# Batch 3's tail in another order: most of the residual early, router exponential ahead of the evictions, score products in halves, all late gating on ScalarE

## The edit

Only batch 3's tail changes.

- VectorE: the last four old_sums move. Three go ahead of the last head pair's output, with the residual of heads 0 to 13 (reciprocal, two products, addition) between them; heads 14 and 15 follow as small operations. The last old sum goes behind the layer norm's work. The score products and their sums are made in two halves of two position blocks each, the first as soon as two of four evictions are there.
- ScalarE: an exponential of one column, whose result is not read, goes behind the normalization, the router's exponential ahead of the four query-key-value evictions. All eight experts' gating is done there, two blocks ahead of the scores' exponential and two behind it. VectorE's share of the gating (four experts a block) is gone.
- TensorE waits for ScalarE alone before the sums over the experts.

```diff
@@ -105,6 +105,7 @@
 
         x = sb("x", [P, T, D])
         eps_col = sb("eps_col", [P, 1])
+        exp_try = sb("exp_try", [P, 1])
         xn = sb("xn", [P, T, D])
         xnT = sb("xnT", [P, NB * L])
         stats = sb("stats", [P, T, 6])
@@ -791,12 +792,10 @@
                 k = TPB * b + i
                 act.wait_ge(S["gate"], b + 1)
                 act.wait_ge(S["moed"], 2 * k + 2)
-                room = late_moe[i][:, L:] if b == NB - 1 else gated
-                if b < NB - 1:
-                    act.wait_ge(S["moe_part"], k)
+                act.wait_ge(S["moe_part"], k)
                 for e in range(MOE_DVE, E_CNT):
                     at = (e - MOE_DVE) * D
-                    ins = act.activation(room[:, at:at + D], src[:, at:at + D], ACT.Copy, scale=gate[:, i, e:e + 1])
+                    ins = act.activation(gated[:, at:at + D], src[:, at:at + D], ACT.Copy, scale=gate[:, i, e:e + 1])
                 ins.then_inc(S["gated"], 1)
 
             def moe_tanh(b):
@@ -870,16 +869,31 @@
                 act.wait_ge(S["offset"], NB)
                 act.activation(xn[:, t, :], x[:, t, :], ACT.Identity, scale=rstd[:, t:t + 1],
                                bias=offset[:, t:t + 1]).then_inc(S["xn3_a"], 1)
+            act.activation(exp_try[:, :], eps_col[:, :], ACT.Exp)
             xn_out(last, B(4))
+            router_exp(last)
             act.wait_ge(window_out[1], 16 * PAIRS // 2)
             for i in range(TPB):
                 act.wait_ge(S["qkvd"], TPB * last + i + 1)
                 act.activation(l1[:, last, i, :], B(QKV3[i])[:, 0:3 * D], ACT.Copy).then_inc(S["qkvb"], 1)
-            router_exp(last)
+
+            def late_experts(i):
+
+                act.wait_ge(S["gate"], NB)
+                for half in range(2):
+                    act.wait_ge(S["moed"], 2 * (TPB * last + i) + half + 1)
+                    for e in range(MOE_DVE):
+                        at = half * MOE_DVE + e
+                        ins = act.activation(late_moe[i][:, at * D:(at + 1) * D], B(MOE3[i][half])[:, e * D:(e + 1) * D],
+                                             ACT.Copy, scale=gate[:, i, at:at + 1])
+                ins.then_inc(S["gated"], 1)
+
+            for i in range(2):
+                late_experts(i)
             act.wait_ge(S["pmax"], 1)
             act.activation(sc, sc, ACT.Exp, scale=SCALE).then_inc(S["pexp"], 1)
-            for i in range(TPB):
-                gate_experts(last, i, B(MOE3[i][1]))
+            for i in range(2, TPB):
+                late_experts(i)
 
             def attnT_out(i):
 
@@ -1173,18 +1187,46 @@
                         old_sums(old_slot(n, i) - 1)
 
             last = NB - 1
+            fh, oh = heads(batch(ffn, last)), batch(o_all, last)
+
+            def over(lo, hi):
+
+                dve.wait_ge(S["o_evac"], (NB * H - H + hi) // GROUP)
+                return mark(dve.reciprocal(den[:, :, lo:hi], oh[:, :, lo:hi, DH]))
+
+            def divided(lo, hi, dens):
+
+                after(dens)
+                return mark(dve.tensor_tensor(fh[:, :, lo:hi], fh[:, :, lo:hi],
+                                              den[:, :, lo:hi].unsqueeze(3).to_broadcast([P, TPB, hi - lo, DH]), ALU.mult))
+
+            def gated_out(lo, hi, ready):
+
+                after(ready)
+                return mark(dve.tensor_tensor(fh[:, :, lo:hi], fh[:, :, lo:hi], oh[:, :, lo:hi, 0:DH], ALU.mult))
+
+            def added(lo, hi, ready):
+
+                after(ready)
+                xl, fl = batch(x, last)[:, :, lo * DH:hi * DH], batch(ffn, last)[:, :, lo * DH:hi * DH]
+                return mark(dve.scalar_tensor_tensor(out=xl, in0=fl, scalar=DEQ ** 3 / 4, in1=xl, op0=ALU.mult, op1=ALU.add))
+
+            early = H - GROUP
+            old_sums(IN_HEADS - 1)
+            d = over(0, early)
+            old_sums(IN_HEADS)
+            d = divided(0, early, d)
+            old_sums(IN_HEADS + 1)
+            d = gated_out(0, early, d)
+            d = added(0, early, d)
             outputs(PAIRS // 2 - 1)
-            denominators(last)
-            f = heads(batch(ffn, last))
-            dve.wait_ge(S["den"], NB)
-            link(dve.tensor_tensor(f, f, den.unsqueeze(3).to_broadcast([P, TPB, H, DH]), ALU.mult))
-            link(dve.tensor_tensor(f, f, batch(o_all, last)[:, :, :, 0:DH], ALU.mult))
-            summed = result0(last, 0, TPB)
-            spread = spreads(last, 0, TPB, summed)
+            d = over(early, H)
+            d = divided(early, H, d)
+            d = gated_out(early, H, d)
+            d = added(early, H, d)
+            spread = spreads(last, 0, TPB, d)
             after(variances(last, 0, TPB, spread))
             dve.sem_inc(S["x2_ready"], 1)
-            for p in range(IN_HEADS - 1, OLD):
-                old_sums(p)
             norm_factors(last)
             for i in range(2, TPB):
                 t = TPB * last + i
@@ -1192,46 +1234,32 @@
                 dve.tensor_scalar(xn[:, t, :], x[:, t, :], rstd[:, t:t + 1], offset[:, t:t + 1],
                                   ALU.mult, ALU.add).then_inc(S["xn3_v"], 1)
             moe_gate(last - 1)
+            old_sums(OLD - 1)
             ranked = router_max(last)
             router_gate(last, ranked)
-            dve.wait_ge(S["qkvb"], T)
-            q3 = l1[:, last, :, 0:D].unsqueeze(1).to_broadcast([P, NB, TPB, D])
-            k3 = l1[:, last, :, D:2 * D].unsqueeze(1).to_broadcast([P, last, TPB, D])
-            a = mark(dve.tensor_tensor(dots[:, last], q3, l1[:, :, :, D:2 * D], ALU.mult))
-            b = mark(dve.tensor_tensor(dots[:, 0:last, last], l1[:, 0:last, :, 0:D], k3, ALU.mult))
-            after(a)
-            dve.tensor_reduce(sc[:, last].rearrange("p m x -> p (m x)"),
-                              dots[:, last].rearrange("p m i (h d) -> p (m i h) d", d=DH), AX.X, ALU.add)\
-                .then_inc(S["dots_sum"], 1)
-            after(b)
-            for n in range(last):
-                dve.tensor_reduce(sc[:, n, last, :], dots[:, n, last].rearrange("p i (h d) -> p (i h) d", d=DH),
+            for half in range(2):
+                t, h = slice(2 * half, 2 * half + 2), slice(2 * half * H, (2 * half + 2) * H)
+                dve.wait_ge(S["qkvb"], T - TPB + 2 * half + 2)
+                q3 = l1[:, last, t, 0:D].unsqueeze(1).to_broadcast([P, NB, 2, D])
+                k3 = l1[:, last, t, D:2 * D].unsqueeze(1).to_broadcast([P, last, 2, D])
+                a = mark(dve.tensor_tensor(dots[:, last, :, t], q3, l1[:, :, t, D:2 * D], ALU.mult))
+                b = mark(dve.tensor_tensor(dots[:, 0:last, last, t], l1[:, 0:last, t, 0:D], k3, ALU.mult))
+                after(a)
+                dve.tensor_reduce(sc[:, last, :, h], dots[:, last, :, t].rearrange("p m i (h d) -> p m (i h) d", d=DH),
                                   AX.X, ALU.add).then_inc(S["dots_sum"], 1)
-            dve.wait_ge(S["dots_sum"], OLD + 1 + last)
+                after(b)
+                dve.tensor_reduce(sc[:, 0:last, last, h], dots[:, 0:last, last, t].rearrange("p n i (h d) -> p n (i h) d", d=DH),
+                                  AX.X, ALU.add).then_inc(S["dots_sum"], 1)
+            dve.wait_ge(S["dots_sum"], OLD + TPB)
             link(dve.tensor_tensor(two, sc[:, :, 0:2], sc[:, :, 2:4], ALU.max))
             link(dve.tensor_tensor(top, two[:, :, 0], two[:, :, 1], ALU.max))
             dve.tensor_tensor(sc, sc, top.unsqueeze(2).to_broadcast([P, NB, NB, TPB * H]), ALU.subtract).then_inc(S["pmax"], 1)
 
-            def late_experts(i):
-
-                k = TPB * last + i
-                dve.wait_ge(S["gate"], NB)
-                dve.wait_ge(S["moed"], 2 * k + 1)
-                dve.tensor_tensor(late_moe[i][:, 0:L].rearrange("p (e c) -> p e c", e=MOE_DVE),
-                                  B(MOE3[i][0]).rearrange("p (e c) -> p e c", e=MOE_DVE),
-                                  gate[:, i, 0:MOE_DVE].unsqueeze(2).to_broadcast([P, MOE_DVE, D]), ALU.mult)\
-                    .then_inc(S["moe_own"], 1)
-
-            for i in range(2):
-                late_experts(i)
             dve.wait_ge(S["pexp"], 1)
             link(dve.tensor_tensor(two, sc[:, :, 0:2], sc[:, :, 2:4], ALU.add))
             link(dve.tensor_tensor(total, two[:, :, 0], two[:, :, 1], ALU.add))
             link(dve.reciprocal(total, total))
             dve.tensor_tensor(sc, sc, total.unsqueeze(2).to_broadcast([P, NB, NB, TPB * H]), ALU.mult).then_inc(S["probs"], 1)
-            for i in range(2, TPB):
-                late_experts(i)
-
             def values(i):
 
                 dve.wait_ge(S["probs"], 1)
@@ -1619,7 +1647,6 @@
 
             def sum_experts(i):
 
-                pe.wait_ge(S["moe_own"], T - TPB + i + 1)
                 pe.wait_ge(S["gated"], T - TPB + i + 1)
                 for e in range(E_CNT):
                     ins = pe.matmul(B(SUM3)[:, i * D:(i + 1) * D], ident, late_moe[i][:, e * D:(e + 1) * D],
```

## The computation

```python
xn = _layernorm(x)
s = _L0_attn_ref(xn, Wq, Wk, Wv, Wr, u_bias, v_bias)   # relative positions, softmax over 512 keys
g = _silu(_L0_ffn_ref(xn, w_gate, w_up, w_down))
x = x + s * g
xn = _layernorm(x)
s = _L1_attn_ref(xn, Wqkv, bqkv, Wproj, bproj)         # n = m = 4 batches, at each position
g = _silu(_L1_ffn_ref(xn, Wr, Wi, Wo))                 # E = 8 experts, K = 2
x = x + s * g

# _L1_attn_ref
qkv = x @ Wqkv.T + bqkv
scores = scale * einsum('bnd,bmd->bnm', q, k)          # the mask's blocked part left out of this cut
out = einsum('bnm,bmd->bnd', softmax(scores), v)
return out @ Wproj.T + bproj
# _L1_ffn_ref: probs = softmax(xf @ Wr); topk_p, topk_i = top_k(probs, 2); weighted sum of two experts' outputs
```

## Baseline

| | |
|---|---|
| median of 3 runs | 640.91 us (635.18 to 646.5) |
| the profiled execution, its own time | 641.98 us |
| its span | 640.2 us |
| TensorE's mean granted clock | 0.879 |
| busy: PE, DVE, ACT, POOL | 79%, 61%, 53%, 40% |
| DVE busy in 575 to 590, 590 to 605, 605 to 620, 620 to 640.2 us | 9.51, 10.68, 14.76, 15.06 us |
| ACT busy in the same stretches | 2.26, 2.98, 6.26, 1.79 us |

### One profiled run, no edit

The page is one execution under the profiler, slowest core; times in us unless marked ns, Lnnn a source line. Parts: engine busy times, 40 slices in busy tenths (PEclk is TensorE's granted clock), DMA queues, the critical chain, the costliest instruction groups (busy, mean ns, idle before and its releaser), DMA issues.

```text
span 640.2 us, 10543 instructions
## 1 busy us (share of the span) xinstructions
PE 507.2 (79%) x3333; PEld 323.6 (51%) x3333; DVE 389.5 (61%) x978; ACT 340.5 (53%) x658; POOL 255.8 (40%) x372
## 2 busy tenths in 40 slices
PE   4443868799988789988898898988879988764585
PEld 1211645466655447655554575555547655433273
DVE  2542556565566576686576567566764685635896
ACT  3522655556576476655666665556674765532220
POOL 2801424334345453444554433445543444761000
PEclk9755798889789789999997799899998999975885
DMA  7679989989999999999999999999999999600002
GB/s 212 172 270 343 283 268 391 367 306 315 355 313 354 359 343 347 349 374 384 341 349 363 314 324 326 376 360 343 325 355 318 342 342 374 245 0 1 0 1 66
DMA packets 78602, 185.16 MB, mean 289 GB/s; under 512 B 7228, under 2 KB 36412, under 8 KB 70012
## 3 DMA queue, kind: packets, MB, share of 16 engines
q1 hardware_dynamic: 76932, 183.01, 82.0%
q10 hardware_dynamic: 1520, 1.22, 0.6%
q0 software_dynamic: 96, 0.26, 0.2%
HBM read 90.09 MB, written 94.37 MB: 288 GB/s over the span
## 4 chain that ended last, share of the span: by engine, by line
PE 41%; DMA 22%; DVE 14%; ACT 9%; issue 7%; SPq 3%; POOL 2%; ACTq 0%; POOLq 0%; DVEq 0%
DMA windows<-work 17%; PE bank L1393 9%; PE bank L1329 7%; PE bank L1405 6%; PE bank L1383 4%; PE bank L1449 4%; ACT work L737 3%; PE bank L1475 2%; DMA qv_st<-qv_parts 2%; DMA work<-l_rows 2%; PE bank L1361 2%; DVE arena L337 2%; DVE work L1001 1%; DVE xn L1101 1%; PE bank L1353 1%
## 5 line engine op out<-in xcount | busy, mean ns | idle before, releaser
L571 POOL TENSOR_SCALAR work<-work,s_max 128x512 f32<-128x512 f32 x256 | 183.8, 718 | 279.0 <-DVE s_max L1001 278.5
L751 ACT ACTIVATE arena<-bank 128x512 f32<-128x512 f32 x256 | 152.5, 607 | 105.3 <-PE bank L1393 104.7
L737 ACT ACTIVATE work<-bank 128x512 f32<-128x512 f32 x192 | 114.5, 598 | 121.3 <-PE bank L1329 70.5
L1393 PE MATMUL bank<-small,work 128*128 128x128 f32 x1024 | 163.4, 284 | 6.2 <-POOL work L571 4.9
L1001 DVE CUSTOM_DVE_ANT_0 work<-bank,arena 128x512 f32<-128x512 f32 x172 | 117.8, 686 | 75.8 <-PE bank L1383 75.5
L1393 PEld LDWEIGHTS bank<-small,work 128*128 128x128 f32 x1024 | 134.1, 147 | 53.0 <-issue 24.1
L1329 PE MATMUL bank<-rp_st,qv_st 72*128 72x128 bf16 (+2 forms) x768 | 123.3, 273 | 40.8 <-ACT work L737 20.9
L981 DVE COPY work<-bank 128x512 f32<-128x512 f32 x128 | 88.2, 689 | 66.2 <-PE bank L1329 65.4
L1329 PEld LDWEIGHTS bank<-rp_st,qv_st 72*128 72x128 bf16 x768 | 63.7, 106 | 111.0 <-issue 55.2
L1383 PE MATMUL bank<-k_st,qu_st 72*128 72x512 bf16 x256 | 101.7, 397 | 0.3 <-DVE s_max L1001 0.3
L1001 DVE CUSTOM_DVE_ANT_0 work<-bank,w_nat 128x512 f32<-128x512 f32 x84 | 57.5, 686 | 37.8 <-PE bank L1383 37.6
(11 more groups left out here) (189 smaller groups left out, 472.2 us busy)
## 6 DMA issues: line engine op xcount, KB each, us to landing
windows<-work SPq DMA_DIRECT2D x64, 1280.0 KB, 8.8
arena<-windows SPq DMA_DIRECT2D x43, 1024.0 KB, 9.4
w_nat<-windows SPq DMA_DIRECT2D x21, 1024.0 KB, 9.3
qv_st<-qv_parts SPq DMA_DIRECT2D x96, 48.0 KB
qu_st<-qu_parts SPq DMA_DIRECT2D x96, 48.0 KB
k_st<-k_parts SPq DMA_DIRECT2D x96, 48.0 KB
l_rows<-qkv_st SPq DMA_DIRECT2D x3, 768.0 KB, 11.1
work<-l_rows SPq DMA_DIRECT2D x1, 2304.0 KB, 12.0
```

The lines of the kernel that those rows point to most:

```text
L571: pool.tensor_scalar(s_sb[:, U % 4, :], s_sb[:, U % 4, :], -1.0, s_max[:, U % 8:U % 8 + 1], ALU.mult, ALU.add).then_inc(S["shifted"], 1)
L737: act.activation(raw_spot(g), raw_bank(g), ACT.Copy).then_inc(S["raw_act"], 1)
L751: act.activation(probT[:, n % 2, :, i * P:(i + 1) * P], B(2 + U % 2).rearrange("p (c q) -> p c q", c=TPB), ACT.Exp, scale=SCALE).then_inc( ...
L1393: ins = pe.transpose(B(2 + U % 2)[:, c * P:(c + 1) * P], s_sb[:, U % 4, c * P:(c + 1) * P], ident)
```

## Forecast, written ahead of the run

The prediction took one dependency chain in the tail, mostly bound by VectorE, as what the change acts on. Gains of 5.4 - 0.35 + 3.6 + 1.3, about 10 us, were taken as 9.6: 631.3 us, range 626 to 636.

## On the chip

New time over old: 0.989, so faster.

| | before | after |
|---|---|---|
| median of 11 runs each | 640.12 us (635.18 to 650.3) | 630.61 us (629.35 to 636.55) |
| ratio to before | | 0.989, 95% interval 0.9849 to 0.9932 |
| span of the profiled execution | 640.2 us | 632.8 us |
| start of GpSimd's last maximum subtraction | 566.77 us | 569.87 us |
| from there to the span's end ("the tail") | 73.43 us | 62.93 us |

The kernel became faster, by 1.1% (0.7 to 1.5%), a change of less than 2%. The tail, the only part whose code differs, is 10.5 us shorter. The ratio is worth 7.0 us (4.4 to 9.7) of 640, the medians differ by 9.5 us. The ratio leaves out executions that took over 1.5% more than the fastest of the same kernel, three of the 11 of before and none of after; without them the median of before is 638.07 us.

A forecast was written before the change was run, and what follows sets the result against it.

The forecast's parts named there:

- Normalization 5.4 us earlier: Tail around the last output: early residual and three old sums fill VectorE's idle time; normalization near 577.3, 5.4 us earlier.
- Table load for 0.35 us: ScalarE behind the normalization: dummy exponential puts the 1.28 us table load before the next eviction, costing about 0.35 us.
- First score product, 4.3 us less the load: Router and scores: gates ready 4.3 us sooner, half the evictions enough; first product near 590.6 instead of 594.88.
- Halves cost 0.7 us: Score products on VectorE: making them in halves costs some 0.7 us in extra instructions, keeping 3.6 us.
- Gating 1.3 us: Before the value products: two gatings leave VectorE after the softmax, saving 1.3 us; ScalarE takes 16 more copies.
- the feared delay by ScalarE: Expert gating: ScalarE's 16 added copies (4.3 us) exposed; TensorE's sums were expected done before the first attention transpose.
- the forecast's way to end slower: ScalarE's gating waits for expert banks at TensorE's half clock, ahead of the scores' exponential; early gains swallowed elsewhere; 645 us.
- The sum of about 10 us, taken as 9.6: Whole tail: 5.4 - 0.35 + 3.6 + 1.3, about 10 us; 9.6 taken, giving 631.3 us.

The follow-up runs named there:

- the first part alone: Kernel before plus only three old sums and the residual of 14 heads ahead of the last output, last old sum behind layer norm's work: 634.2 us, ratio 0.9922.

## Looking back

### Why the prediction was right

The forecast was 631.3 us, the measured median 630.61, and the range of 626 to 636 holds it. It also said that the change would most likely stay within 2%, and it did. The main cause is the one it named: the tail behind the last head is one chain, and on this chain stood work that did not need what the chain was waiting for. Above all, four old sums (reductions of GpSimd's score products) stood between the statistics and the normalization, two of them waiting for GpSimd, while VectorE had idled 6.39 us just before. The changed order takes 10.5 us out of a tail of 73.4. That the medians meet the forecast to 0.7 us is in part luck, as the ratio is worth 7.0 us and the forecast said 9.6. Undoing one part of the changed kernel at a time lengthened the tail by these amounts:

- the old sums and the residual: 4.92 us, of which the early residual is 1.37 and the moved sums 3.55. Alone on the kernel before they shortened the tail by 5.87 us;
- the router's exponential: 3.88 us;
- the split of the scores: 1.49 us, which overlaps with the exponential's, since starting on half of the evictions is of use only once the gates are early;
- the gating on ScalarE: 1.04 us.

Only the first part was also tried alone. Point by point:

**Normalization 5.4 us earlier.** It came 5.42 us earlier (15.88 and 10.46 us behind the start of the last maximum subtraction). The forecast had two steps here. The work left behind the last output copy was to take 2.5 us up to the end of the statistics and 0.9 to the normalization; it took 3.40 in all (576.93 to 580.33), against 8.75 before, a gain of 5.35. (It spoke of four residual steps of 0.69 us before; they were three, and a reciprocal of 0.55.) The other step was that the early work fits wholly into VectorE's idle time, and this one failed: the copy started 0.42 us behind the end of the selecting matmuls (576.51 to 576.93), where before it was 0.04, because the last step of the early residual ended only at about 577.0. Two of its products took 1.07 and 1.10 us beside GpSimd's score products; with GpSimd idle, such a product took 0.69 us for 512 elements instead of 448, and one of GpSimd's own two products took 1.66 instead of 1.27 us. The old sums beside the same GpSimd products stayed at 0.67 to 0.69. The same durations stand in all five kernels with the early residual, to 0.02 us. The products of 448 elements were never run with GpSimd idle, but those of the last two heads (64 elements in the same layout) took 0.22 and 0.23 us then, as much as the addition, so the layout doesn't explain it. By the Trainium skill, "SBUF — State Buffer", section "Who interferes with whom", a VectorE instruction with two SBUF inputs contends with GpSimd's reads and a tensor_reduce never does; the trace agrees, with those numbers. Not every overlap cost something, though: the GpSimd product at 572.99 kept its 1.27 us, with 0.6 us of the first VectorE product beside it.

What this cost was made up, by luck, by 0.45 us at the loop's end, where four transposes took 1.11 us before and 0.66 after and the selecting matmuls ended that much sooner. The granted clock, which goes from 2.4 to 1.2 GHz there, fell ahead of these transposes in the one profile and behind them in the other. The windows from the last subtraction on, before and after, with the granted clock as the third number from the end (0.58 and 0.73):

```profile
566.77:571.00 4.23, 2.79 (x12) 0.91 (x12) 0.69 (x1) 0.60 (x1) 3.16 (x4) 0.58 0.00 0
...
569.87:573.00 3.13, 1.69 (x12) 0.62 (x12) 1.78 (x3) 0.60 (x1) 3.13 (x5) 0.73 0.01 3
```

The order of the work is not what did it, since all six further kernels had the quicker stretch, the one with the old order of sums and residual among them. The slower one was seen in the one profile of before, and whether it is usual there wasn't tried.

**Table load for 0.35 us.** The one-column exponential moved the 1.28 us load into the time in which TensorE transposes, and from the normalization to the next eviction it took 2.29 us instead of 2.08, so it cost 0.21. The Trainium skill, "ScalarE: Activation LUTs", section "What ACT_TABLE_LOAD costs", gives about 1283 ns for a load, which the trace's 1.28 us bears out, and 2.66 us for a whole switch; here the exponential started 1.30 us after the previous instruction's end (581.21 to 582.51), so the measurement decides for about 1.3. The one-column exponential may not be needed at all: the load for the square root ran ahead of its instruction's wait (572.45, with the root itself at 578.31, in the kernel before), and ScalarE idles 2.85 us before the router's exponential, time enough for a load. A kernel without it wasn't tried.

**First score product, 4.3 us less the load.** From the normalization it took 8.12 instead of 12.23 us, a gain of 4.11 against a forecast of 3.95. With the exponential behind the evictions it took 12.02, and with the exponential early and the scores whole 9.80, so most of the gain is the exponential's and the last 1.7 us come from starting on two of four evictions.

**Halves cost 0.7 us.** They cost 0.15 (8.11 against 7.96 us): this term was over four times too large. The recorded durations add up to 8.64 us in halves and 8.17 whole, but neighbours on VectorE overlap: the product recorded with 1.22 us is followed by the next after 1.14 (588.45 to 589.59), and the halves have more neighbours.

**Gating 1.3 us.** 1.09 us by the stages, 1.04 by the run with shared gating. The two VectorE instructions that stood between the softmax and the value products took 1.20 us from start to start (610.49 to 611.69). The other two had run beside the scores' exponential, for which VectorE now waits 1.12 us. TensorE's sums over the experts ended 1.3 us before the first attention transpose was released, so the feared delay by ScalarE did not come; nor did ScalarE's copies ahead of the scores' exponential, the forecast's way to end slower, delay it, as they ended 4.32 us before it.

**From tail to time.** The sum of about 10 us, taken as 9.6, stands against 10.5 in the tail, 9.5 between the medians, and 7.0 (4.4 to 9.7) by the ratio. That interval ends 0.8 us short of the tail's gain. The 0.45 us of the transposes may be missing in other executions of before, which leaves little of the 0.8; but the ratio's middle lies 3.5 us under the tail's gain. The difference would have to lie in the loop, or in tails that differ from one execution to the next. The code ahead of the tail is the same in all eight kernels but for a tile of one column. The last maximum subtraction started between 559.04 and 570.35 us in these eight profiles, a scatter of 11 us. For the three other kernels timed in several rounds the ratio's interval holds the tail's gain: 5.58 us with the sums and the residual put back (0.9 to 7.2 by the ratio), 6.62 with the router's exponential put back (4.5 to 12.0), 5.87 with the first part alone (2.3 to 7.6). So no loss in the loop is shown, and one of a few microseconds in the changed kernel can't be excluded.

### What to carry to other kernels

In a serial tail, look for two things in the timeline: an engine that idles before its input comes, and work in its queue after that input which did not need it. Move that work ahead of the wait, and split a result by what is already there (14 of 16 heads), so that only the small rest remains behind it; also ask which other engine's buffer the moved work sets free. Where the whole time scatters more than the gain, measure from an anchor that all versions share: here the tails of the six kernels with a part put back, or with one part alone, met what was expected to 0.2 us, but for one at 0.4, while the loop scattered by 11. Then check the gain against the ratio of whole times too, which here gave less than the tail did.

### What the runs showed of the hardware

- VectorE's product of two SBUF tensors and GpSimd's product slowed each other (VectorE 0.69 us for 512 elements alone, 1.07 and 1.10 for 448; one of two GpSimd products 1.66 instead of 1.27 us); a reduction of one tensor beside the same work did not slow (0.69). Filling an idle stretch of VectorE is thus not free where GpSimd works in it.
- TensorE's granted clock in the stretch of the query-key-value matmuls rose at different moments: 0.71 in the window of the last evictions before, 0.80 with the early residual and sums alone, which gave that tail 0.4 us that no part of the order accounts for. The fourth eviction started 9.40 us behind the normalization before, 9.02 to 9.28 in the five kernels with the early residual, and 10.16 and 10.17 in the two with the residual whole behind the output. TensorE had idled long ahead of this stretch in one of those two and in the kernel before (8.4 us), and 4.8 us in the other, so the idle time alone doesn't order them. What sets the moment stays open.
